# Six weight pieces requested ahead of the first expert's gathers

**Profile.** The page is one execution under the profiler, slowest core; times in us unless marked ns, Lnnn a source line. Parts: engine busy times, 40 slices in busy tenths (PEclk is TensorE's granted clock), DMA queues, the critical chain, the costliest instruction groups (busy, mean ns, idle before and its releaser), DMA issues.

```text
span 1221.6 us, 12638 instructions; the slowest of 8 cores (1211.6 to 1221.6 us)
## 1 busy us (share of the span) xinstructions
PE 1023.5 (84%) x4875; PEld 457.7 (37%) x4875; DVE 194.6 (16%) x565; ACT 272.4 (22%) x407; POOL 181.3 (15%) x225
## 2 busy tenths in 40 slices
PE   2767205999999999999999999999999999999600
PEld 0322102444444444444444444444444444444200
DVE  1455671000100010001000100100010000000043
ACT  0333103310241123013301330133013301330044
POOL 0013303200302030103200320032002200200200
PEclk9666557999999999999999999999999999999855
DMA  9677978999999999999999999999999999920289
GB/s 269 200 249 163 225 129 140 173 189 173 174 167 182 171 174 162 189 172 159 163 188 175 145 164 188 167 142 168 187 164 153 173 182 172 164 48 1 36 237 346
DMA packets 38521, 208.30 MB, mean 171 GB/s; under 512 B 4352, under 2 KB 4736, under 8 KB 21568
## 3 DMA queue, kind: packets, MB, share of 16 engines
q0 software_dynamic: 27968, 163.61, 79.4%
q1 hardware_dynamic: 9552, 42.73, 10.4%
q10 hardware_dynamic: 944, 1.17, 0.3%
HBM read 303.98 MB, written 37.75 MB: 280 GB/s over the span
## 4 chain that ended last, share of the span: by engine, by line
PE 81%; DVE 6%; DMA 4%; issue 3%; ACT 3%; POOL 1%; ACTq 1%; DVEq 0%; POOLq 0%; SPq 0%
PE bank L554 37%; PE bank L575 37%; DMA b1f<-b 2%; PE bank L580 2%; DVE sq_scr L733 2%; PE bank L531 1%; ACT ring L945 1%; DMA x1acc<-outsb,idx 1%; DMA ring<-x1acc 1%; ACT exT L916 1%; PE bank L424 1%; PE bank L407 1%; PE bank L486 1%; DVE ring L706 1%; PE bank L488 1%
## 5 line engine op out<-in xcount | busy, mean ns | idle before, releaser
L554 PE MATMUL bank<-exT,ring 128*128 128x512 bf16 x2048 | 454.7, 385 | 13.3 <-ACT exT L916 12.8
L575 PE MATMUL bank<-ring,big 128*128 128x512 bf16 x2048 | 456.5, 379 | 0.0
L554 PEld LDWEIGHTS bank<-exT,ring 128*128 128x128 bf16 x2048 | 201.7, 99 | 260.4 <-issue 28.5
L575 PEld LDWEIGHTS bank<-ring,big 128*128 128x128 bf16 x2048 | 194.8, 98 | 236.2 <-issue 12.7
L927 ACT ACTIVATE big<-bank,b1f 128x512 bf16<-128x512 f32 x256 | 175.9, 688 | 287.2 <-PE bank L554 287.2
L330 POOL DMA_DIRECT2D ring<-w x128 | 73.8, 587 | 470.0 <-PE bank L554 203.5
L821 DVE TENSOR_SCALAR outsb<-bank,G 128x512 f32<-128x512 f32 x64 | 48.0, 751 | 599.6 <-PE bank L580 599.6
L916 ACT ACTIVATE exT<-bank 128x1024 bf16<-128x1024 bf16 x32 | 32.5, 1024 | 455.5 <-PE bank L531 455.5
L354 POOL DMA_INDIRECT x1acc<-outsb,idx x32 | 50.7, 1583 | 107.8 <-DVE outsb L821 99.4
L338 POOL DMA_INDIRECT exg<-x1bf,idx x32 | 33.1, 1035 | 146.3 <-DVE idx L803 139.6
L802 DVE COPY dg<-bank 128x20 f32<-128x20 f32 x8 | 1.4, 179 | 293.3 <-DMA x1acc<-outsb,idx 264.1
(11 more groups left out here) (151 smaller groups left out, 316.5 us busy)
## 6 DMA issues: line engine op xcount, KB each, us to landing
ring<-w POOLq DMA_DIRECT2D x128, 1024.0 KB, 31.4
big<-xT SPq DMA_DIRECT2D x4, 2048.0 KB, 14.4
ring<-x1acc SPq DMA_DIRECT2D x16, 512.0 KB, 14.0
out<-ring SPq DMA_DIRECT2D x16, 512.0 KB, 16.9
ring<-x SPq DMA_DIRECT2D x3, 2048.0 KB, 20.4
x1acc<-ring SPq DMA_DIRECT2D x3, 2048.0 KB, 9.6
x1bf<-ring POOLq DMA_DIRECT2D x3, 1024.0 KB, 12.6
outsb<-x SPq DMA_DIRECT2D x1, 2048.0 KB, 29.3
```

The lines of the kernel that those rows point to most:

```text
L554: mm = tensor.matmul(bank[kk % 2][:], slot[gi % RING][:, kt, 128 * jj:128 * (jj + 1)], exT2[e % 2][:, kt * KSEL:(kt + 1) * KSEL], start=(k ...
L575: mm = tensor.matmul(PS4[sN][:], h1T(8 * q + f)[:, 128 * sN:128 * (sN + 1)], slot[gi % RING][:, f, :], start=(q == 0 and f == 0), stop=False)
```

**Old kernel.**

| | before |
|---|---|
| time, median of 3 runs | 1223.47 us (lowest 1222.45) |
| the profiled execution's own time | 1223.13 us |
| its span, slowest of 8 cores | 1221.6 us (cores 1211.6 to 1221.6) |
| TensorE matmuls busy | 1023.5 us, 84% |
| VectorE, ScalarE, GpSimd busy | 194.6, 272.4, 181.3 us |
| first projection's matmuls (line 554) | 454.7 us busy, 13.3 us idle before them, 12.8 of it until ScalarE's exT (line 916) |
| second projection's matmuls (line 575) | 456.5 us busy, 0.0 us idle before them |
| last gather of expert 0, in the chain of waits | issued 189.60 us, 4.69 us until landed |
| GpSimd's queue | 163.61 MB, 79.4% of 16 engines' span |

**Reference program.**

```python
# layer 1, per batch element
Q, Kf, V = elu(x @ Wq.T) + 1, elu(x @ Wk.T) + 1, x @ Wv.T     # 64 wide
out = (Q . cumsum(Kf V)) / (Q . cumsum(Kf) + 1e-6)
x1 = layernorm(x + out @ Wo.T)
# layer 2
Sm = softmax(x1 @ Wg.T)                  # (2048, 8), transposed to (8, 2048)
G, I = top_k(Sm, 512)                    # per expert
ex = x1[I]                               # gathered rows, (8, 512, 1024)
h1 = gelu(ex @ W1 + b1)                  # W1: (8, 1024, 4096)
y = G * (h1 @ W2 + b2)                   # W2: (8, 4096, 1024)
out = layernorm(x1 + scatter_add(y at I))
```

**Modification.** The wait for x1acc's stores and the requests of pieces 9 to 14 (wload(8) to wload(13)) now stand ahead of the first expert's gathers, which wait for the indices. Pieces 7 and 8 (wload(6), wload(7)) stay behind the gathers, as their slots hold the selection's scratch.

```diff
             gpsimd.wait_ge(s_x1b, 16 * NG)
+            gpsimd.wait_ge(s_x1st, 16 * NG)
+            for gi in range(8, RING):
+                wload(gi)
             gathers(0)
             wload(6)
             wload(7)
-            gpsimd.wait_ge(s_x1st, 16 * NG)
-            for gi in range(8, RING):
-                wload(gi)
             for gi in range(RING, E * NPC):
```

**After the run.** New time over old: 1.0207, so slower.

| | before | after |
|---|---|---|
| time, median | 1224.72 us | 1248.91 us |
| lowest | 1222.45 us | 1248.03 us |
| span of the profiled execution, slowest core | 1221.6 us (core 5) | 1246.5 us (core 2) |
| last gather of expert 0, same cores | issued 189.60, landed 194.29 us | issued 189.53, landed 221.84 us |
| first projection begins, same cores | 200.00 us | 227.55 us |

The changed kernel takes 1.0207 times as long, 95% interval 1.0181 to 1.0232. One more execution of the kernel before, taken beside it, makes its median 1224.72 us here. In some executions, of the kernel before too, the cores of one die show a lower granted clock and the time is 6 to 16% longer, and all ratios and intervals, and the medians from here on, leave them out. By these medians, 1223.47 us before and 1248.91 us after, the change costs 25.4 us.

The account below looks back on a forecast made before the run. The prediction took TensorE to bound the kernel from the first expert's start to the last one's end, with the first gathers setting that start. Sum: 1223.5 + 20.5 = 1244 us, range 1235 to 1251.

Parts of the forecast that it names:

- What held the first expert: First expert's gathers: GpSimd's queue is worked off in order, so they land behind the six pieces, 20 to 22 us later.
- The size of the idle time: Before the first gathers: DMA engines idle from about 173 us; six pieces, 6.1 to 7 us each, are too many.
- When the pieces end: DMA queue ahead of the first gathers: six pieces take 37 us or somewhat more and end at 210 to 212 us.
- What the gathers cost behind them: First expert's gathers, issued at 184 us behind the pieces: land at 214 to 217 us instead of 194.3 us.
- The size of the loss: Whole kernel: TensorE starts the first expert 20 to 22 us later, adding 20.5 us, 1.7% more.
- The 2% line: Whole kernel's time: chance 0.85 of staying within 2%, 0.14 of being slower by over 2%.
- That nothing comes back: TensorE from the first expert on: gets back nothing of the 20 to 22 us, since no matmul waited for a piece.
- The strongest way to the other side: First gathers: they don't queue behind the pieces, or pieces run at twice the rate; nothing lost, end at 1223 us.

**Why the prediction was right.**

**What held the first expert.** The forecast was that pieces put ahead of the first gathers are worked off first, in order, and that the gathers then land too late. That is the main cause, and it is shown. With six pieces ahead the last gather took 32.3 us to land in place of 4.7, while its issue stayed at 189.5 us. With two, four and six pieces requested ahead of the gathers the kernel took 1.0009, 1.0106 and 1.0207 times as long as before; with six requests that bring half a piece each, three pieces' bytes in all, 1.0070. When the pieces stayed behind the gathers and the DMA engines were kept just as full by loads from the sync engine's queue, some of them pending until 253 us, the gathers landed within 11.8 us. So it is the bytes ahead in GpSimd's own queue that count, not the requests, the early wait or busy engines as such. The Trainium skill agrees: "DMA: Bandwidth & Descriptors" says, under "Queues, rings and completion order", that each DMA engine goes round robin between the queues that have work, a packet at a time. Its section "SWDGE vs HWDGE vs iDMA" adds that GpSimd's software-made descriptors have one queue allocated, so converting loads and gathers share it.

**The size of the idle time.** The forecast took the DMA engines as idle from 173 us until the gathers, and so six pieces as too many. That holds: with two pieces ahead nothing was lost, and each one beyond them cost about 6 us.

**When the pieces end.** This term was mis-sized, and it is why the gathers landed later than forecast. The forecast let the six pieces start at 173 us, where the engines had run idle before the change, and end at 210 to 212 us. Their 37 us were right: from 180.2 us to about 217.5 us on the slowest core (an estimate from five landings 6.15 us apart), and from 179.3 to 215.9 us on another core, whose trace has the sixth landing. The start was wrong. The second of the two older pieces, which stand ahead of the six, landed at 180.2 us. Some 2 us of the 7 were there before the change, where it landed at 175.2 us and the 173 us came from the engines' mean busy share. The other 5 us are new: it took 38.4 us from issue to landing in place of 33.1. In the changed kernel's execution the store of x1bf just ahead of it had also taken longer, 25.7 us in place of 22.3, and it had landed before the first of the six was requested, so the new requests are not the whole cause. What is stays open.

**What the gathers cost behind them.** The forecast put the last gather's landing 4 to 5 us behind the last piece (214 to 217 us against 210 to 212). It was about 4 us on the slowest core by the same estimate, 3.2 us on the core that shows both, and 3.4 us with only four pieces ahead. That term was about right. The pieces requested behind the gathers landed behind them, at 227.8 and 232.9 us, so the order of the queue held throughout. For that order the forecast had pointed to the second expert's gathers, 39.6 us under way behind "some five pieces". In the trace before the change it was more: when they were issued, from 230.2 us, the four pieces requested from 208 to 229 us had not landed, nor had the last few of the eight requested from 190.6 us, the last of which landed at 245.8 us. Six to seven pieces at 6.15 us make 37 to 43 us, which bears the reading out better than five would; the slip did not enter the sum.

**The size of the loss.** The last gather landed 27.5 us later, where 20 to 22 had been forecast. The end of the kernel gave 2.7 us of it back, which the forecast did not have, so part of the agreement of 1248.9 us with the forecast 1244 us is luck. The kernel lost 2.07% (1.81 to 2.32) where 1.7% had been forecast, inside the range of 1235 to 1251 us. The 2% line, which had been held likely not to be reached, lies inside the interval.

**That nothing comes back.** The forecast was that TensorE, which never waited for a piece, keeps the whole delay. Between the start of the first expert's first projection and that of the last expert's (its unbroken 57.1 us run of matmuls) there are 833.9 us in both profiled executions: 1033.89 - 200.00 and 1061.42 - 227.55. The weights were in SBUF earlier and served nobody. Of the 27.5 us, 24.9 remain in the span; the difference is in the last stage, where the last scatter-add landed 9.22 us after its issue in place of 11.95. Why it was shorter was not tried.

**The strongest way to the other side** was that the gathers would not queue behind the pieces, or the pieces would run twice as fast in the quiet stretch. Neither happened: the rate there was lower (149 to 151 GB/s from 170 to 180 us), not higher.

**What to carry to other kernels.**

A prefetch into idle DMA time is free only as long as its bytes are through before the next urgent transfer of the same queue is issued: compare bytes over measured rate with the gap, here two pieces against six. The gap starts when what is already queued has landed, and that can move: it was 175 us before this change and 180 us after it. Ask first whether anyone waited for what is prefetched; TensorE had no idle time before a weight piece, so even the two pieces that fitted brought nothing. If an urgent transfer must stay in one queue with bulk loads, the bulk belongs behind it or, where it needs no conversion, on another queue, at the price of sharing the engines (some 7 us for the gathers here).

**What the runs showed of the hardware.**

- The loads that convert float32 to bfloat16 filled the DMA engines at about 150 to 170 GB/s written. Loads of the same weights without conversion, from the sync engine's queue, with the gathers among them, wrote 333 to 342 GB/s at the same full share. The converting load reads two bytes for each one that it writes, so by this estimate both read at about the same rate.
- Six pieces requested within 3.2 us, with two older ones still under way, did not hold up GpSimd: it was free to issue the gathers at 184 us. Only the transfers queued, and the engine that issued them shows nothing of it; the landing times do.
- Four gathers of 0.26 MB each took 3.9 to 5.2 us to land in an empty queue, 9.8 to 11.8 us beside another full queue, and 30.6 to 32.6 us behind six pieces in their own. There everything landed in the order of its issue: the fifth piece at 211.4 us, the last gather at 221.8 us, and the two pieces requested after it at 227.8 and 232.9 us.
